# Splitting 25 of 36 expert weight units under the second phase's shared tiles instead of in the first phase

## The diff under test

Phase 1 splits only the first N1 = 11 units (steps -3 to 7), none in the loop or later. The other 25 are loaded into a ring of 8 buffers in phase 2, and each is split in one step of its pipeline, from step -6 on (tile p's down product is in step p + 1), by one ScalarE copy with a scale and one VectorE instruction. TensorE waits for all 25 ahead of the first routed tile. Six loads are issued ahead of the pad copies, the others in SyncE's steps. SyncE's loop in phase 2 is written out, and the stores of tiles 0 to 11, formerly all ahead of its steps, are spread over them. In DRAM the units now lie by expert (two up, two down).

```diff
--- before.py
+++ after.py
@@ -44,7 +44,9 @@
 NU = (E + 1) * 4
 DW = D + 2
 GP, TK = D, D + 1
-UP, DOWN = 0, 2 * (E + 1)
+UP, DOWN = 0, 2
+N1 = 11
+NW = NU - N1
 ND = 12
 UNROLL = 4
 
@@ -330,9 +332,9 @@
             def unit_of(tile_of, s, after=0):
 
                 if s is None:
-                    return tile_of(LN1) + -after
+                    return None
                 s -= after
-                return Idx(s - FIRST) if 0 <= s - FIRST < NU else None
+                return Idx(s - FIRST) if 0 <= s - FIRST < N1 else None
 
             def stat_step(tile_of, s):
 
@@ -426,19 +428,19 @@
                     u = unit_of(tile_of, s, 1)
                     if u is not None:
                         pool.wait_ge(w_hi, u.at(1, 1))
+                        nc.gpsimd.tensor_tensor(WFL[:, bass.ds(u.at(1), 1), :].rearrange("p o n -> p (o n)"),
+                                                stage[:, u.slot(2), :],
+                                                WFH[:, bass.ds(u.at(1), 1), :].rearrange("p o n -> p (o n)"),
+                                                ALU.subtract).then_inc(w_lo, 1)
+
+                    t = tile_of(PROJ)
+                    if t is not None:
+                        pool.wait_ge(rots, t.at(1, 1))
+                        wait(pool, qt, t.at(1, -1))
                         c = tile_of(SCAT)
                         if c is not None:
                             pool.wait_ge(pos_done, c.at(1, 1))
                             pool.wait_ge(xn2_done, c.at(1, 1))
-                        nc.gpsimd.tensor_tensor(WFL[:, bass.ds(u.at(1), 1), :].rearrange("p o n -> p (o n)"),
-                                                stage[:, u.slot(2), :],
-                                                WFH[:, bass.ds(u.at(1), 1), :].rearrange("p o n -> p (o n)"),
-                                                ALU.subtract).then_inc(w_lo, 1)
-
-                    t = tile_of(PROJ)
-                    if t is not None:
-                        pool.wait_ge(rots, t.at(1, 1))
-                        wait(pool, qt, t.at(1, -1))
                         nc.gpsimd.tensor_tensor(QR[:, t.slot(2), :], QKC[:, 0:D], swp[:, 0:D], ALU.add)
                         wait(pool, kt, t.at(1, -1))
                         if t.c % 2 == 0:
@@ -448,7 +450,7 @@
 
                     t = tile_of(SCAT)
                     if t is not None:
-                        if u is None:
+                        if tile_of(PROJ) is None:
                             pool.wait_ge(pos_done, t.at(1, 1))
                             pool.wait_ge(xn2_done, t.at(1, 1))
                         for k in range(2):
@@ -858,7 +860,7 @@
                     if d is not None:
                         wait(pe, f_gelu, d - 1)
                         pe.wait_ge(rots if d % 2 == 0 else g_done, T)
-                        pe.wait_ge(w_lo, DOWN + 2)
+                        pe.wait_ge(w_lo, 4)
                         pe.wait_ge(x2_lo, d + 1)
                         h = f_hT[d % 2].rearrange("p (f n) -> p f n", f=FC)
                         for f in range(FC):
@@ -1020,7 +1022,7 @@
 
         E0 = T - ND
         NP = E0 + NJ
-        RX, RY = 8, 4
+        RX, RY, RS = 8, 4, 8
         with ExitStack() as c2:
             s2 = lambda name, shape, dt=F32: sb(name, shape, dt, c2)
             xg = s2("xg", [P, RX, DW])
@@ -1028,6 +1030,7 @@
             g = s2("g", [P, 2, F])
             hs = s2("hs", [P, 2, 2, FC, P], F16)
             yb = s2("yb", [P, RY, D])
+            stage2 = s2("stage2", [P, RS, F])
             nt, cum, delta, junk2 = (s2(n, [P, 2, E + 1]) for n in ("nt", "cum", "delta", "junk2"))
             oneE = s2("oneE", [P, NL + 2])
             nti = s2("nti", [P, NL], I32)
@@ -1055,13 +1058,16 @@
             y_out, s_out = sem("y_out"), sem("s_out")
             tanhed, share_done, gain_halved = sem("tanhed"), sem("share_done"), sem("gain_halved")
             written = sem("written")
+            w2_in = [sem(f"w2_in{k}") for k in range(RS)]
+            w2_hi, w2_lo = sem("w2_hi"), sem("w2_lo")
             added = [sem(f"added{k}") for k in range(RY)]
 
             LOAD, XTR, UPS, HTR, DNS = 4, 2, 1, 0, -1
+            WLOAD, WPREP = 12, 6
             LOOPS = ((2, 10), (E0 + 5, E0 + 69))
-            STEPS = (-4, NP + 1)
-
-            def steps2(eng, step):
+            STEPS = (-6, NP + 1)
+
+            def steps2(eng, step, looped=True):
 
                 def kind(p):
                     return "routed" if E0 <= p else "shared"
@@ -1069,7 +1075,7 @@
                 def straight(s):
                     step(lambda k: (Idx(s + k), kind(s + k)) if 0 <= s + k < NP else (None, None))
                 at = STEPS[0]
-                for a, b in LOOPS:
+                for a, b in LOOPS if looped else ():
                     for s in range(at, a):
                         straight(s)
                     with eng.Fori(0, (b - a) // RX) as i:
@@ -1093,6 +1099,11 @@
 
                 return p + ND
 
+            def expert_unit(at, offset):
+
+                v, _ = at(offset)
+                return v if v is not None and v.c < NW else None
+
             def landed(n, k):
 
                 return (n - k + RY - 1) // RY
@@ -1101,6 +1112,13 @@
 
             @block.sync
             def _(sp):
+                def load_unit(v):
+
+                    wait(sp, w2_lo, v.at(1, 1 - RS))
+                    sp.dma_start(stage2[:, v.slot(RS), :], wf_d[bass.ds(v.at(1, N1), 1)].rearrange("o p n -> p (o n)")
+                                 ).then_inc(w2_in[v.slot(RS)], 16)
+                for v in range(WLOAD - WPREP):
+                    load_unit(Idx(v))
 
                 sp.wait_ge(zrows_known, 1)
                 sp.dma_start(by_expert[NL * CAP:NL * CAP + SPARE * P, :], pad_d[NL * P:PADS * P, :]).then_inc(zfill, 16)
@@ -1118,9 +1136,6 @@
 
                     sp.dma_start(out_d[bass.ds(t.at(P), P), :],
                                  X[:, bass.ds(t.at(1), 1), :].rearrange("p o d -> p (o d)")).then_inc(written, 16)
-                for t in range(ND):
-                    put(Idx(t))
-
                 def step(at):
                     p, kind = at(LOAD)
                     if kind == "routed":
@@ -1128,11 +1143,17 @@
                         wait(sp, added[j.slot(RY)], j.per(RY, 16, 16 * (1 - RX // RY)))
                         r = sp.value_load(ints[0:1, bass.ds(j.at(1), 1)], min_val=0, max_val=NL * CAP + SPARE * P - P)
                         sp.dma_start(xg[:, j.slot(RX), :], by_expert[bass.ds(r, P), :]).then_inc(xg_in[j.slot(RX)], 16)
+                    v = expert_unit(at, WLOAD)
+                    if v is not None:
+                        load_unit(v)
+                    p, kind = at(UPS)
+                    if kind == "shared" and p.c < ND:
+                        put(p)
                     p, kind = at(DNS)
                     if kind == "shared":
                         sp.wait_ge(s_out, p.at(1, 1))
                         put(token_tile(p))
-                steps2(sp, step)
+                steps2(sp, step, looped=False)
                 for k in range(RY):
                     sp.wait_ge(added[k], 16 * landed(NJ, k))
 
@@ -1197,6 +1218,11 @@
                         wait(act, added[j.slot(RY)], j.per(RY, 16))
                         nc.scalar.activation(yb[:, j.slot(RY), :], yD[p.slot(2)][:, :], ACT.Copy,
                                              scale=share[:, j.slot(2):j.slot(2) + 1]).then_inc(y_out, 1)
+                    v = expert_unit(at, WPREP)
+                    if v is not None:
+                        act.wait_ge(w2_in[v.slot(RS)], v.per(RS, 16, 16))
+                        nc.scalar.activation(WFH[:, bass.ds(v.at(1, N1), 1), :].rearrange("p o n -> p (o n)"),
+                                             stage2[:, v.slot(RS), :], ACT.Copy, scale=WS).then_inc(w2_hi, 1)
                 steps2(act, step)
 
             @block.vector
@@ -1279,6 +1305,12 @@
                         wait(dve, y_out, j.at(1, -1))
                         vec.tensor_scalar(share[:, k:k + 1], lean[:, k:k + 1], 1.0, half_gain[:, :], ALU.add, ALU.mult
                                           ).then_inc(share_done, 1)
+                    v = expert_unit(at, WPREP)
+                    if v is not None:
+                        dve.wait_ge(w2_hi, v.at(1, 1))
+                        vec.scalar_tensor_tensor(out=row(WFL, v + N1), in0=stage2[:, v.slot(RS), :], scalar=WS,
+                                                 in1=row(WFH, v + N1), op0=ALU.mult, op1=ALU.subtract
+                                                 ).then_inc(w2_lo, 1)
                 steps2(dve, step)
 
             @block.tensor
@@ -1310,7 +1342,7 @@
                         pe.load(regs, ints[0:1, bass.ds(Idx(c, j.i, j.n).at(1, NJP), 4)])
                         for k in range(4):
                             known[c + k, j.i is None] = pe.snap(regs[k], min_val=0, max_val=E - 1)
```

(11 more changed lines are left out.)

## The computation

```python
x = x + jnp.tanh(g_xattn[0]) * _L0_xattn_ref(_layernorm(x, axis=-1), ctx_1024, ctx_1024, ...)
x = x + jnp.tanh(g_ffn[0]) * _L0_ffn_ref(_layernorm(x, axis=-1), L0_ffn_Wg, L0_ffn_Wu, L0_ffn_Wd, L0_ffn_W1, L0_ffn_W2)
...
    # _L0_ffn_ref: T = 4096 tokens, D = 256, F = 512, E = 8, TOP_K = 2
    probs = jax.nn.softmax(xt @ Wg, axis=-1)
    topv, topi = jax.lax.top_k(probs, TOP_K)
    topv = topv / jnp.sum(topv, axis=-1, keepdims=True)
    cw = jnp.zeros((T, E), x.dtype).at[jnp.arange(T)[:, None], topi].set(topv)
    h = _gelu(jnp.einsum('td,edf->tef', xt, Wu))
    y = jnp.einsum('tef,efd->ted', h, Wd)
    moe = jnp.einsum('ted,te->td', y, cw)
    shared = _gelu(xt @ W1) @ W2
    return (shared + moe).reshape(B, S, D)
```

## The kernel as it stood

| | before |
|---|---|
| median of 3 runs | 738.71 us (738.52 to 738.8) |
| profiled execution | 738.9 us, span 736.9 us |
| TensorE (PE) busy | 677.9 us, 92% |
| GpSimd (POOL) busy | 457.1 us, 62% |
| VectorE (DVE) busy | 441.1 us, 60% |
| ScalarE (ACT) busy | 394.5 us, 54% |
| mean granted TensorE clock | 0.983 |
| phase 1, barrier, phase 2 | 0 to 407.6 us, to 413.9 us, to the end |

### Its profile

How to read it: one execution, slowest core, us unless ns; L and a number is a source line. 1 busy time by engine, 2 the same in 40 slices (tenths; PEclk the granted TensorE clock), 3 DMA queues, 4 the chain that set the end, 5 groups by cost and what they waited for, 6 DMA issues and landing times. The chain is left out here.

```text
span 736.9 us, 22195 instructions
## 1 busy us (share of the span) xinstructions
PE 677.9 (92%) x7125; PEld 549.4 (75%) x7126; DVE 441.1 (60%) x1478; ACT 394.5 (54%) x917; POOL 457.1 (62%) x392
## 2 busy tenths in 40 slices
PE   2789999999999999999799499999999999999995
PEld 1667778788787778887588399877777777777774
DVE  5446788888888888888676244433433333333331
ACT  4444655565456545654554144466666666666663
POOL 3467789999999999999993000045445444444454
PEclk9899999999999999999999799999999999999998
DMA  6212122212221222221111461245555555555553
GB/s 246 58 58 60 42 61 88 75 56 86 86 65 64 86 86 61 67 66 59 44 39 39 164 195 52 81 82 85 86 74 83 81 78 85 80 78 85 80 73 42
DMA packets 46022, 58.47 MB, mean 79 GB/s; under 512 B 6130, under 2 KB 38514, under 8 KB 45428
## 3 DMA queue, kind: packets, MB, share of 16 engines
q1 hardware_dynamic: 31668, 39.12, 18.1%
q0 software_dynamic: 14304, 18.69, 16.2%
HBM read 34.91 MB, written 26.83 MB: 84 GB/s over the span
## 5 line engine op out<-in xcount | busy, mean ns | idle before, releaser
L1148 POOL DMA_INDIRECT out<-yb,xg x78 | 121.4, 1557 | 203.5 <-ACT yb L1198 199.7
L1382 PE MATMUL yD<-WFH,hs 128*128 (+1 forms) x784 | 144.4, 273 | 0.2 <-DVE hs L1266 0.2
L406 POOL TENSOR_TENSOR pout<-pin,pexp 128x2 f32<-128x2 f32 x78 | 124.1, 1603 | 20.8 <-DVE pin L724 20.2
L1266 DVE TENSOR_TENSOR hs<-hT,hs 128x512 f16<-128x512 f32 x78 | 53.9, 691 | 110.3 <-ACT hs L1180 110.3
L1382 PE MATMUL yD<-WFL,hs 128*128 (+1 forms) x392 | 106.8, 273 | 0.0
L1356 PE MATMUL uA<-WFH,xgs 128*128 x312 | 105.5, 379 | 0.5 <-issue 0.5
L1382 PEld LDWEIGHTS yD<-WFH,hs 128*128 128x128 f16 x784 | 76.7, 98 | 8.4 <-issue 0.5
L455 POOL DMA_INDIRECT rows_by_expert<-xn,posi x64 | 65.1, 1017 | 22.5 <-issue 15.0
L1169 ACT ACTIVATE g<-uA 128x512 f32<-128x512 f32 x78 | 46.6, 597 | 58.8 <-PE uA L1356 58.8
L523 ACT ACTIVATE rT<-bR 128x256 f32<-128x256 f32 x32 | 12.3, 383 | 122.0 <-PE bR L969 99.0
L643 DVE TENSOR_TENSOR sim<-bS,c 128x512 f32<-128x512 f32 x96 | 63.3, 687 | 23.7 <-PE bR L969 14.8
(11 more groups left out here) (179 smaller groups left out, 1735.0 us busy)
## 6 DMA issues: line engine op xcount, KB each, us to landing
xg<-rows_by_expert SPq DMA_DIRECT2D x78, 129.0 KB, 2.6
stage<-wf_in SPq DMA_DIRECT2D x36, 256.0 KB
X<-x_in SPq DMA_DIRECT2D x32, 128.0 KB, 2.9
ctxb<-ctx_in SPq DMA_DIRECT2D x32, 128.0 KB
out<-X SPq DMA_DIRECT2D x32, 128.0 KB, 1.8
rows_by_expert<-pad_in SPq DMA_DIRECT2D x16, 129.0 KB, 4.3
rows_by_expert<-pad_in SPq DMA_DIRECT2D x1, 1806.0 KB, 8.1
out<-yb,xg POOLq DMA_INDIRECT x78, 3.9
```

The costliest lines, as they stand in the source:

```text
L406: nc.gpsimd.tensor_tensor(pout[:, m.slot(2), a:b], pin[:, m.slot(2), a:b], pexp[:, a:b], ALU.pow).then_inc(done, 1)
L1148: pool.indirect_dma_start(out_d[:, :], bass.IndirectOffsetOnAxis(ap=xg[:, j % RX, TK:TK + 1].bitcast(I32), axis=0), yb[:, j % RY, :], None ...
L1266: vec.tensor_tensor(flat(hs[:, p.slot(2), 1]), hidden(p, kind), flat(hs[:, p.slot(2), 0]), ALU.subtract).then_inc(h_lo, 1)
L1382: z = mm(yD[p.slot(2)][:, :], st, mo, start=k == 0 and q_ == 0, stop=k == FC - 1 and q_ == 2)
```

## Expected

Phase 1 was taken as bound by full GpSimd, with TensorE nearly full and allowing little gain, phase 2 by full TensorE: 738.7 - 9 + 14 = 743.7 us, range 735 to 750 us.

## Timing with the edit

Change in run time: +1.9%.

| | before | after |
|---|---|---|
| median | 738.62 us (735.15 to 738.80, 4 runs) | 750.91 us (750.62 to 753.85, 4 runs) |
| ratio, 95% interval | | 1.0187 [1.0148, 1.0226] |
| profiled execution | 738.9 us, span 736.9 us | 753.85 us, span 751.9 us |
| first matmul of phase 2 | 413.88 us | 414.15 us |
| from there to the end of the span | 323.0 us | 337.8 us |

The account below looks back on a forecast made before the run.

Parts of the forecast that it names:

- a gain of 9 us in the first phase: First phase, GpSimd subtract and two ScalarE copies gone: 0.25 us for each of 20 looped steps, 0.8 us for five last.
- a loss of 14 us at the start of the second: Start of phase 2: 12.5 us of TensorE lost waiting for unit 6, about 1.5 us more at a lower clock.
- a stall at the start of the second phase: Unit 6, issued after the pad-copy wait, lands near 436 us; TensorE stands from about 425.5 to near 438 us, 12.5 us.
- 1.5 us more at a lower clock: Start of phase 2, after TensorE's idle stretch: a lower clock costs about 1.5 us.
- the added splits fit under the shared tiles: Phase 2, shared tiles: added ScalarE and VectorE work fits under full TensorE, 36 matmuls or 2.67 us a tile.
- the pace that TensorE would reach: First phase: 12.4 matmuls a us at 80 to 120 us, against 12.0 at 200 to 280 us, allows little gain.

## Looking back

### Why the prediction was right in direction and wrong in size

I forecast slower, 743.7 us with a range of 735 to 750 us; the kernel takes 750.9 us, just outside. The two terms were a gain of 9 us in the first phase and a loss of 14 us at the start of the second. The loss came much as forecast, 14.8 us; of the gain only about 2.5 us came, and that put the time above the range.

**The main cause, a stall at the start of the second phase: right, with its size.** The kernel became slower because of this stall. SyncE issues 17 pad copies and waits for them before it loads any of the late weight units from number 6 on, and ScalarE, in order, stands before that unit. I forecast that TensorE stops near 425.5 us and goes on near 438 us, 12.5 us lost and 1.5 us more at a lower clock. The trace shows it idle for 11.95 us up to 438.42 us, behind an idle 1.47 us up to 423.65 us, and then the lower granted clock until 441.2 us, in which one up product (24 matmuls) took 2.74 us and not 1.34 us. The second phase grew from 323.0 to 337.8 us, by 14.8 us. With the pad copies spread one a step behind the loads, and their wait ahead of the first routed row, it took 325.8 us, and the kernel 739.1 us, level with the kernel before (ratio 0.9999, interval 0.9975 to 1.0023). So 12 of the 14.8 us are the place of these copies. With only the wait moved and the copies left in place, TensorE still stood 10.5 us: the 12.5 us in which SyncE issues 16 copies are the larger part.

**What the sum left out in the second phase: small.** I said that the added splits fit under the shared tiles. In the steady part they do: TensorE is busy 20.0 of 20 us there. At the edges they don't. With the copies spread, the second phase was still 3.0 us longer than with the 25 units neither loaded nor split (322.8 us): units 0 to 5 must land and be split before ScalarE gets to the first tiles, TensorE stood 1.4 and 0.6 us ahead of these (0.2 us and nothing without the units), and 0.8 us more stood at the first routed tile, for a cause that stays open. The changed kernel holds such costs too (1.47 us ahead of the long gap, where the kernel before had 0.30 us, and 1.14 us at the first routed tile, where it had 0.45 us). My 14 us held none of these; that the sum of the loss still came within 1 us is in part luck, as the long gap was 0.5 us shorter than forecast.

**The gain in the first phase: the step that failed.** I took 0.25 us for each of 20 looped steps and 0.8 us for each of five last ones, 9 us. Phase 1's part alone, the 25 units neither loaded nor split, brought 4.8 us (734.3 beside 739.0 us, ratio 0.9935, interval 0.9902 to 0.9969); and 14.8 us in the second phase less the 12.3 us measured leaves 2.5 us of gain in the changed kernel, if its untraced runs lost as much in the second phase as the traced one. In the loop the step fell from 10.59 to 10.48 us (169.41 and 167.68 us for 16 steps), 0.11 us and not 0.25 us, though a GpSimd subtract of 1.16 us had gone and GpSimd had shown nearly no idle time. Over the 20 looped steps that is 2.1 us and not 5 us.

I had read the 12.4 matmuls a us of an earlier stretch (80 to 120 us) against 12.0 at 200 to 280 us as the pace that TensorE would reach. Those windows don't hold whole steps. ScalarE copies the attention result (128 x 256) once a step, and the starts of these copies can serve as marks. Windows cut at them (us, then busy us and instructions of PE, PEld, DVE, ACT and POOL, then clock, DMA share and GB/s), before the change for four steps early on, for four later ones and for 16, and then for 16 after it:

```profile
83.72:125.74 42.02, 40.85 (x513) 34.01 (x514) 36.13 (x138) 23.17 (x57) 35.61 (x33) 1.00 0.22 65
221.31:263.76 42.45, 40.96 (x513) 34.05 (x514) 37.37 (x143) 23.16 (x57) 39.88 (x37) 1.00 0.24 75
136.78:306.19 169.41, 163.72 (x2049) 136.15 (x2050) 148.24 (x569) 92.61 (x224) 159.14 (x145) 1.00 0.24 74
```
```profile
136.80:304.48 167.68, 163.22 (x2049) 136.11 (x2049) 138.21 (x569) 76.05 (x193) 142.98 (x129) 1.00 0.16 50
```

Four steps hold 513 matmuls in either stretch, and the earlier ones, with GpSimd busy for 85% of them, took 10.5 us a step against 10.6 us later. Read so, the same stretch promises 0.1 us a step, which is what came. A second bound was in the same trace: TensorE was idle for 5.69 of the 169.41 us, 0.36 us a step (by the modelled ends of its matmuls), and while TensorE has the same work a step can hardly fall by more than that; after the change it is idle for 0.28 us.

What sets the step was put to the test on the changed kernel. One VectorE subtract of 0.68 us done twice in each step made it 11.09 us, longer by 0.61 us. One GpSimd add of 0.73 us done twice left it at 10.48 us. So after the change the step is TensorE's own work, busy 10.2 of 10.48 us, and short waits for VectorE and ScalarE: time added to VectorE ahead of a product shows up, and GpSimd has at least 0.7 us of slack beside it. Before the change GpSimd waited for no other engine, and its weight subtract started every 10.61 us (142.54 to 301.66 us, 15 steps). So GpSimd may well have set the step then, but only 0.1 us above the chain that took over. Whether its work itself made up this 0.1 us, or the time by which it held up VectorE, was not tested.

**A term that was not in the sum: the clock in the last steps of the first phase.** There TensorE idles often, as the input tiles have run out: at 340 to 350 us it was busy 8.22 of 10 us in after and 7.84 of 10 us in the run with the copies spread. In the profiled run of after its granted clock then stood at the lower level from 349.0 to 366.1 us; in that of before from 356.7 to 360.1 us; in the two runs of the experiments with the pad copies spread and with no late units, with the same first phase as after, not at all. Why it fell in one and not in the others the traces don't show: TensorE was idle for longer in the run where it stayed up. The last three of ScalarE's copies show the cost, first in after, then with the copies spread:

```profile
345.25 0.38 ACT L525 ACTIVATE rT<-bR 128x256 f32<-128x256 f32 x1 [3.52 <-PE bR L971]
356.26 0.38 ACT L525 ACTIVATE rT<-bR 128x256 f32<-128x256 f32 x1 [4.21 <-PE bR L971]
367.51 0.37 ACT L525 ACTIVATE rT<-bR 128x256 f32<-128x256 f32 x1
```
```profile
344.28 0.38 ACT L525 ACTIVATE rT<-bR 128x256 f32<-128x256 f32 x1 [3.52 <-PE bR L971]
352.82 0.38 ACT L525 ACTIVATE rT<-bR 128x256 f32<-128x256 f32 x1 [2.74 <-PE bR L971]
361.23 0.38 ACT L525 ACTIVATE rT<-bR 128x256 f32<-128x256 f32 x1 [0.64 <-PE bR L971]
```

22.26 us for the two steps against 16.95 us: 5.3 us, in the profiled execution alone. Before, they took 19.43 us (348.18 to 367.61). The last five steps, from the mark of step 27 to that of step 32, took 51.24 us before (316.37 to 367.61), 47.85 us with the copies spread and 53.16 us in after. So at the full clock they gain 3.4 us where I forecast 4, part of it because the kernel before had 3.4 us at the lower level; a profile with 17.1 us at that level gives it all back, which is why phase 1 ended at the same time in the two traces. Whether the change makes the lower level likelier in these steps stays open: it was there in three of the five profiles with the first phase of after or with one GpSimd add more in it, for 17.1, 10.2 and 10.2 us, in the one with the VectorE subtract twice for 3.4 us, and in the one profile of before for 3.4 us. I didn't try to keep TensorE busy there.

### What to carry to other kernels

Work that was moved under a full engine cost nothing in the steady part here, but it came with loads, and on an engine that issues transfers in order a load stands behind all that was issued or awaited before it: look at what that queue does at the moment when the first moved piece is due, and count its issue time as well as the landing. When an engine without idle time is relieved, the step can fall only to the next longest chain; the idle time a step of the second fullest engine, 0.36 us here, bounds it from the trace of before. After the change, add a piece of work to an engine and see how much of it shows up in the step. Compare paces over whole steps: windows of round length gave 12.4 against 12.0 matmuls a us where whole steps held the same 513.

### What the runs showed of the hardware

- Small VectorE operations with SBUF inputs waited for a running GpSimd instruction to end. The groups of instructions at 136 to 306 us, before and after, for the 128 x 1 subtract of two SBUF inputs and a 128 x 8 compare:

```profile
L707 DVE TENSOR_SCALAR hot<-c,ix 128x8 f16<-128x8 f32 x16 | 9.6, 600 | 0.0
...
L693 DVE TENSOR_TENSOR xn<-m 128x1 f32<-128x1 f32 x16 | 6.5, 407 | 0.0
```
```profile
L709 DVE TENSOR_SCALAR hot<-c,ix 128x8 f16<-128x8 f32 x16 | 3.9, 245 | 0.2
...
L695 DVE TENSOR_TENSOR xn<-m 128x1 f32<-128x1 f32 x16 | 2.6, 163 | 0.0
```

  The subtract took 407 ns on average before and 163 ns after, the compare 600 and 245 ns. One step before the change shows why (timeline, VectorE and GpSimd):

```profile
248.61 1.16 POOL L433 TENSOR_TENSOR WFL<-stage,WFH 128x512 f32 x1
249.39 0.39 DVE L693 TENSOR_TENSOR xn<-m 128x1 f32<-128x1 f32 x1
250.41 0.72 POOL L446 TENSOR_TENSOR KZ<-QKC,swp 128x256 f32<-128x256 f32 x1
250.51 0.65 DVE L707 TENSOR_SCALAR hot<-c,ix 128x8 f16<-128x8 f32 x1
```

  The 128 x 1 subtract ends with GpSimd's weight subtract (249.78 and 249.77 us), in 15 of 16 steps to within 0.02 us. The compare ends with GpSimd's add of 128 x 256 (251.16 and 251.13 us), in 15 of 16 steps to within 0.04 us; the changed kernel still has that add, but it ends before the compare starts. The Trainium skill, "SBUF — State Buffer", section "SBUF: two separate sides", states that GpSimd and VectorE share a port pair that whichever starts first holds for the whole instruction, and that an operation of VectorE with two SBUF inputs wants it, against a GpSimd instruction that reads SBUF. By that the 128 x 1 subtract waited for the GpSimd instruction to end, and the trace agrees: 249.78 and 249.77 us. VectorE's busy time at 120 to 200 us fell from 69.5 to 65.9 us with the same work, and of the 0.6 us that the two instructions lost in a step only 0.11 us reached the step's length.
- SyncE took 12.15 us to issue 16 DRAM-to-DRAM copies whose addresses come from registers, about 0.7 us from one to the next, and 3.01 us for 6 weight loads with a fixed address, 0.5 us each.
- The time of one kernel went with its mean granted clock: with the copies spread, ten runs on one chip took from 735.28 us at 0.988 to 741.42 us at 0.976.
